# A float32 mixture of experts on one core: other ways to make the weight sums of the seven-product step, with the gate's small products moved

## The edit

The first step's sums no longer pass through VectorE: ScalarE writes -W11 and -W22 into free tiles, SyncE's queue stores them (and a copy of W21) to `spare`, and in steps 2 to 5 GpSimd's queue adds onto them in DRAM. In steps 1 to 6 T1 and T3 are each made by one adding DMA (W12 from DRAM onto -W11 or -W22), T2 and T4 by VectorE: T4 at the head of the step, T2 of the next step after the block C22 of this one. In step 7 T3 stays on VectorE. W11 has one fixed place instead of rotating through three, and W22 is negated after the relu of C22 instead of before it. Three left low parts of the first step move from GpSimd to VectorE. The gate's first products move behind product T1 (they were ahead of it), its second ones between the halves of product T2, and from chunk 1 on `parts` lies in `x_raw` instead of `gated`. In the first step the banks of C21 and C22 are exchanged.

```diff
 QUARTERS = 4
-OF_W11, OF_W21, OF_W12, OF_W22, OF_T2, OF_X0, OF_X1 = range(7)
-PLACE = {W21: OF_W21, T4: OF_W21, T1: OF_W12, W22: OF_W22, T2: OF_T2}
-PLACE_OF_W11 = (OF_W11, OF_X0, OF_X1, OF_W11, OF_X1, OF_W11, OF_X1, OF_W11)
+OF_W11, OF_W21, OF_W12, OF_W22, OF_T2, OF_T3 = range(6)
+PLACE = {W11: OF_W11, W21: OF_W21, T4: OF_W21, T1: OF_W12, W22: OF_W22, T2: OF_T2, T3: OF_T3}
 LEFT_OF_QUARTER = ((A11, A21), (A12, A22), (A11, A21), (A12, A22))
 LEFT_ORDER = ((A11, A21, A12, A22, S1, S2, S4, S3),) + (tuple(range(7)),) * 3
-LOW_BY_POOL = ((S1, S2, S4, S3), (S4, A22), (S4, A22), (S4, A22))
-LOW_BY_DVE = ((A11, A21, A12, A22),) + ((A11, A12, S1, S2, S3),) * 3
+LOW_BY_POOL = ((S3,), (S4, A22), (S4, A22), (S4, A22))
+LOW_BY_DVE = ((A11, A21, A12, A22, S1, S2, S4),) + ((A11, A12, S1, S2, S3),) * 3
 def mmoe_kernel(nc, x, we, wg, wt1, wt2, out):
...
-        parts = gated[0:2 * GATES, 0, 0, :].rearrange("g (i r) -> g i r", r=P)
+        parts_of = [(gated[:, 0, 0, :] if c == 0 else x_raw[2][:, 0, :])[0:2 * GATES, :].rearrange("g (i r) -> g i r", r=P)
+                    for c in range(CHUNKS)]
         gt_raw = [x_raw[b // 2][:, b % 2 * 2:b % 2 * 2 + 2, :].rearrange("p k n -> p (k n)") for b in range(RING)]
...
                 s = S % STEPS
                 if j in SPARE:
                     at = s * 4 + SPARE[j]
+                    if s == 0:
+                        sp.wait_ge(spare_sum[j], 16)
+                    else:
+                        sp.wait_ge(spare_out[j], spared(s))
                     sp.dma_start(flat(raw[b]), spare[at * P:(at + 1) * P, :]).then_inc(raw_in[b], 16)
...
             first_load(OF_W12)
             sp.dma_start(wg_raw, wg).then_inc(wg_in, 16)
             first_load(OF_W22)
-            spare_to_dram(0, T1)
-            spare_to_dram(0, T2)
-            wait_left_low(sp, 0, S2)
-            sp.wait_ge(sums_made, sums(0, S4))
+            sp.wait_ge(w11_negated, 1)
+            first_spare(T1, flat(slots[OF_T2]))
+            wait_low(sp, OF_W11)
             load(operand(1, W11))
+            wait_low(sp, OF_W21)
+            load(operand(1, W21))
+            sp.wait_ge(w22_negated, 1)
+            first_spare(T3, flat(terms))
+            first_spare(T2, flat(terms))
             wait_low(sp, OF_W22)
             load(operand(1, W22))
-            spare_to_dram(0, T3)
-            spare_to_dram(0, T4)
-            free(0, T4)
-            wait_low(sp, OF_W21)
-            load(operand(1, W21))
+            first_spare(T4, we_quarter(0, OF_W21))
+            spare_to_dram(1, T1)
+            wait_low(sp, operand(1, W11))
+            load(operand(2, W11))
             for s in range(1, STEPS):
                 last = s == STEPS - 1
-                spare_to_dram(s, T1)
-                if s == 1:
-                    wait_left_low(sp, 0, S3)
-                elif s == 2:
-                    wait_low(sp, OF_W11)
-                    free(0, T3)
-                elif not last:
-                    free(s - 1, T3)
-                if not last:
-                    load(operand(s + 1, W11))
-                else:
-                    free(s - 1, T3)
-                    load_x(1, 1)
                 last_tiles(s - 1, 0)
                 last_tiles(s - 1, 1)
+                if not last:
+                    spare_to_dram(s, T3)
                 spare_to_dram(s, T2)
+                if last:
+                    wait_sum(sp, s, T2)
+                    load_after_sum(LOOP, s, T1)
                 last_tiles(s - 1, 2)
                 last_tiles(s - 1, 3)
-                spare_to_dram(s, T3)
+                if last:
+                    spare_to_dram(s, T3)
                 spare_to_dram(s, T4)
-                if s == 2:
-                    free(1, T3)
+                if s == 1:
+                    wait_left_low(sp, 0, S2)
+                    sp.wait_ge(sums_made, sums(0, S4))
                     load_x(1, 0)
+                wait_low(sp, operand(s, W22))
+                load(LOOP + 1 if last else operand(s + 1, W22))
                 if last:
-                    wait_sum(sp, s, T2)
-                    free(s, T1)
-                    load(LOOP)
-                wait_low(sp, operand(s, W22))
-                load(operand(s + 1, W22) if not last else LOOP + 1)
-                if last:
-                    free(s, T3)
-                    load(LOOP + 2)
-                free(s, T4)
-                load(operand(s + 1, W21) if not last else LOOP + 3)
+                    load_after_sum(LOOP + 2, s, T3)
+                load_after_sum(LOOP + 3 if last else operand(s + 1, W21), s, T4)
+                if not last:
+                    spare_to_dram(s + 1, T1)
+                if s + 2 < STEPS:
+                    wait_low(sp, operand(s + 1, W11))
+                    load(operand(s + 2, W11))
+                if s + 2 == STEPS:
+                    wait_low(sp, operand(s, T3))
+                    sp.wait_ge(spare_out[T3], spared(s))
+                    load_x(1, 1)
             for m in range(LOOP + RING, LOOP + 2 * RING):
                 load_after(m)
...
-        first_banks = {C11: bank_a, C21: bank_b[0], C12: bank_e, C22: bank_b[1]}
...
-                return slots[b][:, :, :].rearrange("p k n -> p (k n)")
-
-            def add_up(S, j):
+            def w12(S):
+                at = S % PAIRS * 2 * HALVES + S // PAIRS + HALVES
+                return we_rows[at * P:(at + 1) * P, 0:KQ * N]
+
+            def add_w12(S, j):
                 if j == T1:
-                    pool.wait_ge(w11_negated, S)
-                    at = S % PAIRS * 2 * HALVES + S // PAIRS + HALVES
-                    upon, term_in = PLACE[T1], we_rows[at * P:(at + 1) * P, 0:KQ * N]
+                    pool.wait_ge(w11_negated, S + 1)
+                else:
+                    pool.wait_ge(w22_negated, S + 1)
+                pool.dma_start(slots[PLACE[j]][:, :, :].rearrange("p k n -> p (k n)"), w12(S), accum_op=ALU.add
+                               ).then_inc(sum_in[j], 16)
+
+            def add_to_first_spare(j):
+                pool.wait_ge(spare_out[j], 16)
                 if j == T2:
-                    pool.wait_ge(w22_negated, S)
-                    wait_sum(pool, S, T1)
-                    upon, term_in = PLACE[T2], flat(PLACE[T1])
-                pool.dma_start(flat(upon), term_in, accum_op=ALU.add).then_inc(sum_in[j], 16)
+                    pool.wait_ge(spare_sum[T1], 16)
+                if j == T4:
+                    pool.wait_ge(spare_sum[T2], 16)
+                rows = {n: spare[SPARE[n] * P:(SPARE[n] + 1) * P, :] for n in SPARE}
+                pool.dma_start(rows[j], {T1: w12(0), T2: rows[T1], T3: w12(0), T4: rows[T2]}[j], accum_op=ALU.add,
+                               max_dma_last_dim=KQ * N * 4
+                               ).then_inc(spare_sum[j], 16)
             for m in range(FIRST):
                 right_lows(m)
-            for j in (S1, S2, S4):
-                left_lows(0, j)
-            add_up(1, T1)
+            add_w12(1, T1)
             right_lows(operand(1, W11))
-            add_up(1, T2)
+            left_lows(0, S3)
+            add_w12(1, T3)
             right_lows(operand(1, W21))
-            left_lows(0, S3)
             for S in range(1, STEPS):
                 right_lows(operand(S, T1))
                 right_lows(operand(S, T2))
                 right_lows(operand(S, T3))
                 if S + 1 < STEPS:
-                    add_up(S + 1, T1)
+                    add_w12(S + 1, T1)
                 else:
                     right_lows(operand(S, W22))
                 right_lows(operand(S, T4))
                 right_lows(operand(S + 1, W11))
-                if S + 1 < STEPS:
-                    add_up(S + 1, T2)
+                if S + 2 < STEPS:
+                    add_w12(S + 1, T3)
                 right_lows(operand(S + 1, W21))
+                if 1 < S < 6:
+                    add_to_first_spare((T1, T3, T2, T4)[S - 2])
             for m in range(operand(STEPS, T1), RIGHTS):
                 S = step_of(m)[0]
                 if S < ALL_STEPS and S % STEPS == 0 and m == operand(S, T1):
...
             def w11_negative(S):
-                act.wait_ge(raw_in[PLACE_OF_W11[S]], came[operand(S, W11)])
-                act.wait_ge(spare_out[T1], spared(S - 1))
-                if S == 1:
-                    act.wait_ge(spare_made, spares(T2))
+                m = operand(S, W11)
+                act.wait_ge(raw_in[slot(m)], came[m])
+                if S == 0:
+                    act.wait_ge(half_in, 16)
+                    to = slots[OF_T2]
                 else:
-                    wait_low(act, operand(S - 1, T1))
-                    wait_sum(act, S - 1, T2)
-                nc.scalar.activation(slots[PLACE[T1]][:, :, :], slots[PLACE_OF_W11[S]][:, :, :], ACT.Copy, scale=-1.0
-                                     ).then_inc(w11_negated, 1)
+                    to = slots[PLACE[T1]]
+                    if S == 1:
```

(231 more changed lines are left out.)

27 lines of the change are left out of this document (12 added, 15 removed).

## The program it belongs to

```python
# x (2048, 1024), We (8, 1024, 1024), Wg (4, 8, 1024), Wt1 (4, 512, 1024), Wt2 (4, 512), all float32
expert_out = jax.nn.relu(jnp.einsum('bd,ehd->bhe', x, We))
gate = jax.nn.softmax(jnp.einsum('bd,ted->bet', x, Wg), axis=1)
gated = jnp.einsum('bhe,bet->bht', expert_out, gate)
h1 = jax.nn.relu(jnp.einsum('bht,tkh->bkt', gated, Wt1))
out = jnp.einsum('bkt,tk->bt', h1, Wt2)
```

## Baseline

| | before |
|---|---|
| time, median of 3 runs | 1680.43 us (1678.56 to 1682.44) |
| profiled execution | 1679.02 us, its span 1677.2 us |
| TensorE (PE) busy | 1616.0 us, 96% of the span |
| VectorE (DVE), GpSimd (POOL), ScalarE (ACT) busy | 1203.0, 1097.0, 794.8 us |
| mean granted TensorE clock | 0.986 |
| PE busy, mean clock, 0 to 100 us | 72.34 us, 0.90 |
| PE busy, mean clock, 100 to 340 us | 228.20 of 240 us, 0.99 |
| PE busy, mean clock, 340 to 420 us | 65.55 of 80 us, 0.91 |
| PE busy, mean clock, 700 to 800 us | 97.68 us, 0.98 |
| the first step's four sums on VectorE, by the chain of waits | 4.41, 4.32, 4.24, 2.20 us, from 34.23 to 49.58 us |

### Profiler output for the unedited kernel

The page is one execution under the profiler, slowest core; times in us unless marked ns, Lnnn a source line. Parts: engine busy times, 40 slices in busy tenths (PEclk is TensorE's granted clock), DMA queues, the critical chain, the costliest instruction groups (busy, mean ns, idle before and its releaser), DMA issues.

```text
span 1677.2 us, 18805 instructions
## 1 busy us (share of the span) xinstructions
PE 1616.0 (96%) x7120; PEld 1336.2 (80%) x7120; DVE 1203.0 (72%) x1619; ACT 794.8 (47%) x880; POOL 1097.0 (65%) x286
## 2 busy tenths in 40 slices
PE   7699999988999999999999999999999999999999
PEld 6487777767888888788888887888888888888887
DVE  7777878894766777966667796766677968667551
ACT  4355555544555555645555555555555423232220
POOL 7567777777888889788888888888888511010000
PEclk9799999999999999999999999999999999999999
DMA  4877797746556855385676555658855697333320
GB/s 179 255 226 248 256 306 235 227 178 250 179 198 242 294 191 200 126 301 201 236 267 225 201 183 231 215 199 262 293 197 199 165 237 164 110 91 101 101 63 1
DMA packets 113833, 336.93 MB, mean 201 GB/s; under 512 B 9296, under 2 KB 77008, under 8 KB 77264
## 3 DMA queue, kind: packets, MB, share of 16 engines
q1 hardware_dynamic: 111728, 321.06, 56.8%
q0 software_dynamic: 2016, 14.68, 4.5%
HBM read 261.23 MB, written 67.14 MB: 196 GB/s over the span
## 4 chain that ended last, share of the span: by engine, by line
PE 74%; DVE 12%; DMA 4%; ACT 4%; issue 3%; POOL 2%; SPq 0%; DVEq 0%; ACTq 0%
PE bank_b L740 14%; PE bank_b L742 13%; PE bank_b L744 13%; PE bank_e L740 7%; PE bank_e L742 7%; PE bank_e L744 7%; DVE gated L996 6%; PE bank_a L740 4%; PE bank_a L742 4%; PE bank_a L744 4%; DMA raw<-we 4%; ACT right_high L569 2%; POOL right_low L506 2%; DVE x_raw L924 1%; DVE raw L954 1%
## 5 line engine op out<-in xcount | busy, mean ns | idle before, releaser
L506 POOL TENSOR_TENSOR right_low<-raw,right_high 128x2048 fp32r<-128x2048 f32 (+1 forms) x239 | 987.3, 4149 | 358.3 <-ACT right_high L569 358.0
L740 PE MATMUL bank_b<-right_high,left_high 128*128 128x512 f32 x1280 | 503.2, 393 | 27.9 <-ACT term L622 13.9
L742 PE MATMUL bank_b<-right_low,left_high 128*128 128x512 f32 x1280 | 501.2, 392 | 0.0
L744 PE MATMUL bank_b<-right_high,left_low 128*128 128x512 f32 x1280 | 500.8, 391 | 0.0
L569 ACT ACTIVATE right_high<-raw 128x2048 fp32r<-128x2048 f32 (+1 forms) x245 | 410.8, 1695 | 79.8 <-PE bank_e L744 40.1
L740 PEld LDWEIGHTS bank_b<-right_high,left_high 128*128 128x128 f32 x1280 | 242.2, 189 | 81.5 <-ACT term L622 16.4
L744 PEld LDWEIGHTS bank_b<-right_high,left_low 128*128 128x128 f32 x1280 | 242.4, 189 | 51.1
L742 PEld LDWEIGHTS bank_b<-right_low,left_high 128*128 128x128 f32 x1280 | 242.6, 190 | 50.1
L996 DVE SCALAR_TENSOR_TENSOR gated<-bank_a,gate,gated 128x512 f32<-128x512 f32 x384 | 257.1, 743 | 11.9 <-ACT bank_a L610 11.4
L740 PE MATMUL bank_e<-right_high,left_high 128*128 128x512 f32 x640 | 249.8, 390 | 0.0
L742 PE MATMUL bank_e<-right_low,left_high 128*128 128x512 f32 x640 | 249.5, 390 | 0.0
(11 more groups left out here) (67 smaller groups left out, 1400.0 us busy)
## 6 DMA issues: line engine op xcount, KB each, us to landing
raw<-spare SPq DMA_DIRECT2D x96, 1024.0 KB, 4.8
raw<-we SPq DMA_DIRECT2D x92, 1024.0 KB, 5.3
blocks<-gated SPq DMA_DIRECT2D x32, 1024.0 KB, 9.1
x_raw<-blocks SPq DMA_DIRECT2D x256, 128.0 KB, 2.8
spare<-raw SPq DMA_DIRECT2D x20, 1024.0 KB, 5.3
spare<-x_raw SPq DMA_DIRECT2D x12, 1024.0 KB, 3.9
raw<-wt SPq DMA_DIRECT2D x32, 256.0 KB, 6.3
raw<-we POOLq DMA_DIRECT2D x7, 1024.0 KB, 8.4
```

The lines of the kernel that those rows point to most:

```text
L506: nc.gpsimd.tensor_tensor(right_low[b][:, k, :], slots[slot(m)][:, k, :], right_high[b][:, k, :].bitcast(F32), ALU.subtract).then_inc(low_ ...
L740: nc.tensor.matmul(bank[:, :], lhs_high[:, k, :], right_high[b][:, k, :], start=opens and k == 0, stop=False, skip_group_check=not opens)
L742: nc.tensor.matmul(bank[:, :], lhs_high[:, k, :], right_low[b][:, k, :], start=False, stop=False, skip_group_check=not opens)
L744: last = nc.tensor.matmul(bank[:, :], lhs_low[:, k, :], right_high[b][:, k, :], start=False, stop=k == KQ - 1, skip_group_check=not opens)
```

## Timing with the edit

About level: a run takes 0.3% more time than it did.

| | before | after |
|---|---|---|
| time, median of 18 runs | 1679.01 us | 1683.72 us |
| ratio, 95% interval | | 1.003 (1.0022 to 1.0038) |
| span of the profiled execution | 1677.2 us | 1681.8 us |
| PE busy | 1616.0 us | 1622.6 us |
| mean granted clock | 0.986 | 0.982 |

What follows compares the result with a forecast made beforehand. PE, busy 96% of the span, sets the time; 58.6 us of waits are what reordering can win. Terms -15 - 5 - 6 - 11 - 8 + 7 = -38 give 1642 us, within 1628 to 1664.

Steps and rivals of the forecast that it cites:

- The first step loses its waits: Chunk 0 before step 1: PE's 9.0 us wait for the gate's copy and 8.3 us for the weighing go, -15 us.
- Chunk 1's gate wait: Rest of the 14.2 us, hanging on the store of `gated`, goes with the new place of `parts`: -5 us.
- The gate's products, one product later: Their 6.1 us wait for the other bank goes, as one product later the bank has been read: -6 us.
- Steps 2 to 7: VectorE's load stays; W22's negation behind C22's relu shortens the loop ending in ScalarE's copy of term: -11 us.
- The clock gives 8 us back: Granted clock is 0.74 at 40 to 60 us after PE's stall; shorter waits win back 8 us of slower matmuls.
- 7 us given back for DMA: 4 MB of DRAM adds, one more store path in a queue 0.85 busy, and a few new waits: +7 us.
- the rival: T1 and T3 land late behind stores and loads; PE waits some 8 us in six steps, near 1690; slower: 0.05.

## Afterwards

### Why the prediction was wrong

It forecast 1642 us, 37 less than the kernel before; the change measured 1683.72 against 1679.01. The main cause is one longer wait. In steps 1, 2, 3, 5 and 6 VectorE's sum T4, a tensor_tensor on two SBUF tiles, is issued while GpSimd makes the low part of T2 (in step 4 that of T3), and has to wait until GpSimd gives way. T3, made by DMA since the change, is ready early, so its low part follows without a gap, and in steps 1, 3, 5 and 6 the sum came only after both: 9.3 to 11.3 us instead of 2.28. ScalarE's relu and copy stand behind that sum and PE behind the copy, 32.0 us of waits instead of 13.9. With T3's low part held until the sum was made, and nothing else changed, the kernel took 1663.53 us, 20 us less. With T4 cut to a single element in each partition, the sum lasted 7.12 us in step 3 and ended with GpSimd's pair.

A second condition made it so long: a DMA issue of GpSimd's queue directly ahead of its low parts. The four new adds in DRAM put one there in steps 3 to 6. With these adds left out the sums T4 of steps 3, 5 and 6 lasted 3.2 to 4.0 us (1658.66 us in all), and with all four kept but issued one low part earlier, where GpSimd stood idle, 3.1 to 3.4 us (1662.52 us). In step 1 it is the issue of an add onto a tile; there the sum kept its 11.2 us in both kernels.

Point by point:

1. *The first step loses its waits of 9.0 and 8.3 us, since its sums leave VectorE: -15.* Right: both waits are gone. Step 1 began at 60.0 instead of 81.2 us, 21.2 earlier with the clock's part: 40 to 60 us ran at 1.00 instead of 0.74.
2. *Chunk 1's gate wait goes with the new place of its parts: -5.* Right: step 8 took 48.0 instead of 53.7 us, and could have taken 46.0 (point 3).
3. *The gate's products, one product later, no longer wait for the other bank: -6.* Wrong in sign. The 6.1 us went, but these products had covered the time in which GpSimd makes two left low parts (4.80 us) ahead of T1's right low part. With T1's product first, PE waits 4.3 and 4.2 us for it in steps 16 and 24, and each is 3 us longer than before the change. With the gate's products put back ahead of T1 steps 8, 16 and 24 took 2.0, 3.8 and 3.6 us less, and the kernel 1673.25 us.
4. *Steps 2 to 7: "VectorE keeps two sums a step, so its load is the same", and W22's negation behind the relu of C22 shortens the loop: -11.* The step that failed, on its first half. The load in elements is the same, the load in time isn't: before, T3's low part had to wait for T3's sum, so GpSimd was idle while VectorE made T4, 4.90 us for both sums in step 3. T3's new source took that gap away, and a DMA issue ahead of the low parts did the rest. Steps 1 to 7 took 321.0 instead of 295.3 us. The second half was right: VectorE's waits for the relu ahead of C22's weighing, 11.4 us, are gone. In the kernel without the adds in DRAM, whose sums T4 of steps 2 to 6 lasted 3 to 4 us, these five steps took 193.9 us, against 207.0 before: -13. Step 7 took 5.1 us longer there, so steps 2 to 7 together gave 8 of the 11 us. Step 1, for which nothing was forecast, took 49.0 instead of 40.4 us after the change: its sum T4 lasted 11.3 us.
5. *The clock gives 8 us back.* Wrong as a consequence: PE's stalls only moved. After the 7.8 us stall of step 1, 80 to 100 us ran at 0.74; the mean went from 0.986 to 0.982 and PE was busy 6.6 us longer.
6. *7 us given back for DMA, "a queue already 0.85 busy"; the rival: T1 and T3 land late, some 8 us in each of six steps, near 1690 us.* The 0.85 is the mean share of the core's 16 DMA engines, not of one queue. The rival's time is close, but by luck: its mechanism was not what cost the time. Without the adds in DRAM the kernel took 1658.66 us, with the same adds issued one low part earlier 1662.52 us, so 21 of the 25 us between 1683.72 and 1658.66 are not traffic but four issues of some 0.84 us in the wrong place. Late data did show in one step once the sums were short: with the adds issued earlier, step 5 took 45.5 us (39.2 without the adds), ScalarE waited 4.1 us there for a load of weights (1.7), and PE 3.5 us for the low part of W21.

The Trainium skill bears on this in "SBUF — State Buffer", section "Who interferes with whom": "A DVE instruction with two SBUF inputs contends with a GpSimd instruction that reads SBUF". This trace agrees: the sum of two SBUF tiles took 9.41 us beside GpSimd's low parts, and the weighing of a bank beside the same low part took 0.74, its length anywhere. In its section "Summary: rules for kernel authors" the page says that the second one to issue "fully blocks" until the first finishes. The runs show more than one instruction of waiting: the sum of step 3, issued at 156.91 us, waited for the second low part too, which started at 159.3.

With both edits, T3's low part held and the gate's products ahead, the kernel takes 1656.25 us, 1.3% less than before. Of the 14 us that it still is above the forecast, part lies in steps 1, 5 and 7: in that kernel the sum T4 of step 1 still lasts 6.84 us, step 5 takes 48.5 us (39.2 in the kernel without the adds in DRAM), and PE waits 4.9 and 4.0 us in step 7, where VectorE has T3, T4 and the sums of x. That was not tried further.

### What to carry to other kernels

Before an instruction's duration is taken over into a new order, look at what the other engine was doing beside it: a VectorE sum of two SBUF tiles has its 2.28 us only where it finds no low part of GpSimd under way, and a dependency that looks like a cost (T3's low part after T3's sum) may be what keeps it so. When a small piece of PE work is moved to avoid one wait, ask which other wait it had been covering. Put the DMA issues of GpSimd's queue where GpSimd waits anyway, not directly ahead of a run of its own work. And when leaving out some transfers makes a kernel faster, keep them and move their issue before blaming the traffic.

### What the runs showed of the hardware

- VectorE can lose more than one turn. A sum of two SBUF tiles that was issued during one low part of GpSimd was passed over by the next low part in 12 of 25 cases and then lasted up to 11.3 us.
- How far into the low part it was issued does not decide it: 0.28 to 3.04 us for the twelve, 0.42 to 3.73 us for the 13 that came in between. In all twelve GpSimd's low parts overlap by 0.28 to 0.37 us and the run of them began directly behind a DMA issue of GpSimd's queue; in all 13 the overlap is 0.03 to 0.06 us and the run began after idle time. Why stays open.
- When the sum comes in between, GpSimd pays: the pair of low parts took 11.3 us instead of 9.4.
- A tensor_tensor of one element in each partition lasted up to 9.12 us in that place.
- So four issues of some 0.84 us each on GpSimd's queue were worth some 21 us of the kernel's time by their place alone.
